# A four-lane graph network on one core: third norm's sum left in PSUM, small steps moved between engines, and all turn lists laid out anew

## The edit

- t3 writes its sum back into PSUM bank 1 of the lane, where bn3, sv and x3 read it; before it went to the SBUF tile `tmp`. The exponential, which writes that bank, now waits for x3.
- s8, the scaled scores, is a step of GpSimd in place of VectorE.
- The shift of each norm (nb1 to nb4) is two instructions of one column each, with the reciprocal root as a pointer scalar, in place of one instruction of two columns.
- The factor of the last layer, deg / rowsum, is had as the reciprocal of rowsum * (1 / deg); one reciprocal serves deg and its clipped form together.
- The strings of turns of all engines are new, and some steps change places within a lane. In the string of PE, a lane's Ka and K now stand side by side, with Z many turns behind.

```diff
-STEPS_GP = """aTl, Bel, w_col, xl, xb, rsh, Vl, rs1, x1l, X1l, x1b, X2l, rs2, x2l, x2Tl, rs3, x3l, Al, rs4"""
+STEPS_GP = """aTl, Bel, w_col, xl, rsh, Vl, xb, rs1, x1l, x1b, X1l, X2l, rs2, x2l, x2Tl, rs3, s8, x3l, Al, rs4"""
-TURNS_PE = """00w0000110 0w00102211 010w211222 1113020100 1232002003 1001300112 3311200101 2300113311 3032222001
-    1003221112 2302022012 0003131033 1120233232 3200011330 0123311102 0210022313 0030303111 2200112300
...
+TURNS_PE = """000w000110 0w00010011 1221120010 0112001001 2200200211 w211200120 1001133212 0131100303 3023231122
+    1112232233 0012232320 1101001330 0223322233 0330011233 0033122121 1200113300 3330010011 2230011002
...
-            def normalise(n, dst):
+            def normalise(n, dst, source=tmp):
...
-                        last = nc.scalar.activation(dst[q][:, t, :], tmp[q][:, t, :], ACT.Identity,
+                        last = nc.scalar.activation(dst[q][:, t, :], source[q][:, t, :], ACT.Identity,
...
             def exponential(q, it):
+                act.wait_ge(*after("x3", q, it))
                 act.wait_ge(*after("leaky", q, it))
...
-                    nc.vector.scalar_tensor_tensor(col(q, NB), mv(q)[:, :, 0], -1.0, col(q, RS), ALU.mult, ALU.mult)\
-                        .then_inc(dv_done[q], 1)
+                    for t in range(T):
+                        last = nc.vector.tensor_scalar(col(q, NB)[:, t:t + 1], mv(q)[:, t, 0:1], col(q, RS)[:, t:t + 1],
+                                                       -1.0, ALU.mult, ALU.mult)
+                    last.then_inc(dv_done[q], 1)
...
-                nc.vector.reciprocal(col(q, RDEG), col(q, DEGC)).then_inc(dv_done[q], 1)
+                nc.vector.reciprocal(col(q, RRAW, 2), col(q, DEG, 2)).then_inc(dv_done[q], 1)
...
-                nc.vector.scalar_tensor_tensor(tmp[q][:, :, :], bank[q][1], 0.0, cur[q][:, :, :],
+                nc.vector.scalar_tensor_tensor(bank[q][1], bank[q][1], 0.0, cur[q][:, :, :],
...
-                    last = nc.vector.scalar_tensor_tensor(hid[q][:, t, :], tmp[q][:, t, :], 0.125, v_row[:, :],
+                    last = nc.vector.scalar_tensor_tensor(hid[q][:, t, :], bank[q][1][:, t, :], 0.125, v_row[:, :],
...
-            def s8(q, it):
-                own(q, "sv", it)
-                dve.wait_ge(*after("rs3", q, it))
-                nc.vector.tensor_tensor(col(q, S8), col(q, SRAW), col(q, RS), ALU.mult).then_inc(dv_done[q], 1)
...
-                nc.vector.reciprocal(col(q, RREC), ps[q][:, :, F]).then_inc(dv_done[q], 1)
+                nc.vector.tensor_tensor(col(q, QINV), ps[q][:, :, F], col(q, RRAW), ALU.mult).then_inc(dv_done[q], 1)
...
-                nc.vector.tensor_tensor(col(q, QQ), col(q, RREC), col(q, DEG), ALU.mult).then_inc(dv_done[q], 1)
+                nc.vector.reciprocal(col(q, QQ), col(q, QINV)).then_inc(dv_done[q], 1)
...
-                "bn3": statistics("t3", WHOLE), "aggr3": aggregate("bn3", WHOLE), "nb3": shift(3),
+                "bn3": statistics("t3", WHOLE, banks1), "aggr3": aggregate("bn3", WHOLE), "nb3": shift(3),
...
+            def s8(q, it):
+                pool.wait_ge(*after("sv", q, it))
+                own(q, "rs3", it)
+                nc.gpsimd.tensor_tensor(col(q, S8), col(q, SRAW), col(q, RS), ALU.mult).then_inc(gp_done[q], 1)
```

More of the change, by code:

```diff
@@ L18 @@
 LEAST = 1.2e-38
[L21 to L26, removed]
+ONCE_SP = """dW1, dbet, dw0, dW2, db1, dgam, dc2, da, dWT, dc1, dC1, dC3, db2, dw, dc3, dC2"""
+TURNS_SP = """w a0 w x0 a1 w w w w w w x1 w w w a2 w w w w w x2 a3 x3 t0 b0 a0 t1 b1 x0 o0 a1 t2 b2 x1 o1 t3 b3 a2 x2 o2
+    t0 b0 a3 x3 o3 t1 b1 a0 x0 o0 t2 b2 a1 x1 o1 t3 b3 a2 x2 o2 t0 b0 a3 x3 o3 t1 b1 a0 x0 o0 t2 b2 a1 x1 o1 t3
+    b3 a2 x2 o2 t0 b0 a3 x3 o3 t1 b1 a0 x0 o0 t2 b2 a1 x1 o1 t3 b3 a2 x2 o2 t0 b0 a3 x3 o3 t1 b1 a0 x0 o0 t2 b2
+    a1 x1 o1 t3 b3 a2 x2 o2 t0 b0 a3 x3 o3 t1 b1 a0 x0 o0 t2 b2 a1 x1 o1 t3 b3 a2 x2 o2 t0 b0 a3 x3 o3 t1 b1 a0
+    x0 o0 t2 b2 a1 x1 o1 a2 t3 b3 x2 o2 a3 x3 o3 t0 b0 t1 b1 t2 b2 t3 b3 o1 o0 o2 o3"""
 STEPS_PE = """Ka, K, Z, U1a, U1, U0, hT0, hT1, Pa, Pm, Pb, ya, y, Z1a, Z1, X1a, X1, S2a, S2, X2a, X2, S3a, S3, o3a, o3,
@@ L29 @@
 ONCE_PE = """sums, sums2, vT"""
-TURNS_PE = """00w0000110 0w00102211 010w211222 1113020100 1232002003 1001300112 3311200101 2300113311 3032222001
[11 rows of a table removed]
[L42 to L46, removed]
[9 rows of a table removed]
-    0331213001 2223331331 3203122333 0012130022 1233220312 1333113321 2030220121 1330133022 2123021233 33330123"""
@@ L57 @@
-STEPS_DV = """HT, Be, dmax, drec, Dn, Kl, Zl, Upre1, Upre0, hTl0, hTl1, bnh, aggrh, V, t1, bn1, aggr1, nb1, Z1l, S2l, S3l,
-    degc, t2, bn2, aggr2, x2B, nb2, GTl, rdeg, u, t3, bn3, aggr3, sv, nb3, s8, leaky, A, Rl, rrec, q, t4, bn4,
-    aggr4, nb4"""
-ONCE_DV = """g2, W1l, b2half, centre, W2h, W2l, bb, wsub, va, vs, cWT, vrow, vsum, vc"""
-TURNS_DV = """00w0000ww1 w1w0w0w022 10110100ww 01ww231232 210w02w011 01122w1021 1122332310 3301000000 2331002232
[15 rows of a table removed]
-    1201321233 3333"""
-STEPS_GP = """aTl, Bel, w_col, xl, xb, rsh, Vl, rs1, x1l, X1l, x1b, X2l, rs2, x2l, x2Tl, rs3, x3l, Al, rs4"""
@@ L79 @@
-ONCE_GP = """C1l, C2l, C3l, WTl, wl"""
-TURNS_GP = """00001111w0 222w01w02w 20333w1031 3001210011 0201202010 3123120000 2013013122 3123111031 0202023302
[5 rows of a table removed]
-    2023331222 1320231230 1033332332 1122003130 2233121330 1232120313 2302123330 123"""
+TURNS_PE = """000w000110 0w00010011 1221120010 0112001001 2200200211 w211200120 1001133212 0131100303 3023231122
[11 rows of a table added]
+    2331103131 3310222223 0301333002 1113122223 333"""
+STEPS_SC = """aTh, BHh, BHl, xh, Kh, Zh, hTh0, h, hTh1, Vh, x1, x1h, Z1h, X1f, X1h, S2h, X2f, X2h, S3h, x2, x2h, x2Th,
+    GTh, P1c, x3, tanh, x3h, exp, Ah, Rh, out"""
@@ new lines @@
+ONCE_SC = """W1h, C1h, C3h, C2h, WTh, wh"""
+TURNS_SC = """w000001110 1w2w1000w0 12w322w201 0121030031 3000021122 1001100120 1130001030 0221132131 0220310200
[9 rows of a table added]
+    2303311220 2013323303 3113221023 3320203111 0233223313 2110333132 1220002033 0213301113 2122212333 32331023"""
+STEPS_DV = """HT, Be, dmax, drec, Dn, Kl, Zl, Upre1, Upre0, hTl0, bnh, aggrh, hTl1, V, t1, bn1, aggr1, nb1, Z1l, S2l, S3l,
+    degc, t2, x2B, bn2, aggr2, rdeg, nb2, GTl, u, t3, bn3, aggr3, sv, nb3, leaky, A, Rl, qinv, q, t4, bn4,
+    aggr4, nb4"""
@@ new lines @@
+ONCE_DV = """W1l, g2, centre, W2h, W2l, b2half, bb, cWT, wsub, va, vs, vrow, vsum, vc"""
+TURNS_DV = """00w110000w 0w0w0www00 100111022w 1w00101w02 222w131110 3210111221 0200000010 w22ww20210 0000033332
[14 rows of a table added]
+    1202030003 3133033123 1011122232 2102130303 2332130011 3132101222 1232023333 33"""
+STEPS_GP = """aTl, Bel, w_col, xl, rsh, Vl, xb, rs1, x1l, x1b, X1l, X2l, rs2, x2l, x2Tl, rs3, s8, x3l, Al, rs4"""
+ONCE_GP = """C1l, C2l, C3l, WTl, wl"""
+TURNS_GP = """00001111w2 0ww0022w02 3001w33011 3011100102 2200100212 1012200300 1123311323 2123311011 2230022030
[6 rows of a table added]
+    3212123323 31023"""
@@ L223, in mv, with col @@
             return small[q][:, 0:2 * T].rearrange("p (t s) -> p t s", t=T)
-        def col(q, n):
-            return small[q][:, 2 * T + T * n:2 * T + T * n + T]
-        RS, CNT, BE, DMAX, DREC, DN, DEG, DEGC, RDEG, RREC, QQ, S8, NB, SRAW = range(14)
+        def col(q, n, columns=1):
+            return small[q][:, 2 * T + T * n:2 * T + T * (n + columns)]
+        RS, CNT, BE, DMAX, DREC, DN, DEG, DEGC, RRAW, RDEG, QINV, QQ, S8, NB, SRAW = range(15)
         def f32(t):
@@ L262, in graph_layers @@
         x2_home = per_lane(lambda q: crossed[q].rearrange("p (a c b) -> p c a b", a=S, b=B))
+        banks1 = [bank[q][1] for q in range(LANES)]
         def play(turns, steps, once, step_of):
@@ L740, in _ @@
                 "exp": exponential, "x1": normalise(1, cur),
-                "x2": normalise(2, cur), "x3": normalise(3, cur), "out": normalise(4, hid)})
+                "x2": normalise(2, cur), "x3": normalise(3, cur, banks1), "out": normalise(4, hid)})
         @block.vector
@@ L887, in hidden_statistics, with statistics @@
                 last.then_inc(dv_done[q], 1)
-            def statistics(before, which):
+            def statistics(before, which, source=tmp):
                 def step(q, it):
@@ L892, in step @@
                     for t in range(T):
-                        last = nc.vector.bn_stats(st(q, which)[:, t, 0:6], tmp[q][:, t, :])
+                        last = nc.vector.bn_stats(st(q, which)[:, t, 0:6], source[q][:, t, :])
                     last.then_inc(dv_done[q], 1)
@@ L1006, in attention, with r_over_deg @@
                 nc.vector.tensor_tensor(A_[q], bank[q][1], a_buf[q][:, :, :], ALU.mult).then_inc(dv_done[q], 1)
-            def r_inverse(q, it):
+            def r_over_deg(q, it):
                 dve.wait_ge(*after("O", q, it))
-                nc.vector.reciprocal(col(q, RREC), ps[q][:, :, F]).then_inc(dv_done[q], 1)
```

(16 more changed lines are left out.)

## What the kernel has to compute

```
x = ln(x + L0(x, adj)); x = ln(x + L1(x, adj)); x = ln(x + L2(x, adj)); x = ln(x + L3(x, adj))
L0: H = (adj != 0); two hypergraph convolutions  Dn * (H @ (Be * (H^T @ (x @ W^T)))) + b,
    with relu and a layer norm between, plus x
L1: three GCN layers  adj @ (x @ W) + b, relu after the first two
L2: deg = sum(adj, -1); agg = (adj @ x) / max(deg, 1e-6); relu(concat(x, agg) @ W.T)
L3: s = (x @ w) @ a; A = tanh((s_i + s_j) / 8) * 8; A = where(A >= 0, A, 0.1 * A)
    A = exp(A) * adj; A = A / sum(A) * sum(adj); out = (A @ x) @ w
```

## Baseline

| what | before |
|---|---|
| time, median of 3 runs | 924.28 us (920.55 to 924.72) |
| the profiled execution: its time, its span | 922.11 us, 920.3 us |
| PE busy | 878.3 us (95%) |
| VectorE (DVE) busy | 766.5 us (83%) |
| ScalarE (ACT) busy | 667.5 us (73%) |
| GpSimd (POOL) busy | 622.1 us (68%) |
| mean granted TensorE clock | 0.986 |
| longest chain by engine | PE 52%, DVE 28%, ACT 14%, issue 4%, POOL 1% |

### Profiler output for the unedited kernel

How to read it: one execution, slowest core, us unless ns; L and a number is a source line. 1 busy time by engine, 2 the same in 40 slices (tenths; PEclk the granted TensorE clock), 3 DMA queues, 4 the chain that set the end, 5 groups by cost and what they waited for, 6 DMA issues and landing times.

```text
span 920.3 us, 18580 instructions
## 1 busy us (share of the span) xinstructions
PE 878.3 (95%) x6762; PEld 843.2 (92%) x6762; DVE 766.5 (83%) x2167; ACT 667.5 (73%) x1319; POOL 622.1 (68%) x694
## 2 busy tenths in 40 slices
PE   7999899999999999999999999999999999989985
PEld 6899799999999999999999999999999999989975
DVE  5967888888898888898888898888888888877776
ACT  4757687777777777778787777787777777676674
POOL 4956576766776766676766677776667676675663
PEclk8999999999999999999999999999999999999987
DMA  7001111111111111111111111111111111111011
GB/s 239 14 24 36 46 38 57 58 58 47 39 43 47 58 59 46 48 35 47 59 58 58 36 45 37 58 59 58 47 36 37 57 58 59 36 46 36 24 46 47
DMA packets 51710, 46.82 MB, mean 51 GB/s; under 512 B 3363, under 2 KB 47139, under 8 KB 51619
## 3 DMA queue, kind: packets, MB, share of 16 engines
q1 hardware_dynamic: 51618, 45.63, 15.9%
HBM read 28.84 MB, written 16.78 MB: 50 GB/s over the span
## 4 chain that ended last, share of the span: by engine, by line
PE 52%; DVE 28%; ACT 14%; issue 4%; POOL 1%; DMA 0%; ACTq 0%; SPq 0%; POOLq 0%; DVEq 0%
PE ps L364 43%; DVE hid L990 6%; PE ps L552 4%; DVE stats L886 4%; ACT hid L623 3%; DVE stats L893 3%; DVE ps L975 3%; PE ps L483 3%; ACT hid L704 2%; DVE hid L929 2%; DVE tmp L981 2%; ACT op_high L685 2%; DVE K_low L860 2%; ACT aT_high L630 1%; DVE small L902 1%
## 5 line engine op out<-in xcount | busy, mean ns | idle before, releaser
L1071 POOL TENSOR_TENSOR rows_low<-cur,rows_high 128x512 fp32r<-128x512 f32 x128 | 160.4, 1254 | 120.9 <-ACT rows_high L640 117.2
L1148 POOL TENSOR_TENSOR small<-small,minus_half 128x2 f32<-128x2 f32 x160 | 116.3, 727 | 120.5 <-DVE small L902 120.2
L685 ACT ACTIVATE op_high<-ps 128x512 fp32r<-128x512 f32 x160 | 92.6, 597 | 111.1 <-PE ps L364 106.4
L623 ACT ACTIVATE cur<-tmp,small 128x256 f32<-128x256 f32 x192 | 104.9, 596 | 62.1 <-DVE small L910 61.9
L1071 POOL TENSOR_TENSOR op_low<-hid,op_high 128x512 fp32r<-128x512 f32 x96 | 124.8, 1301 | 16.1 <-ACT op_high L647 12.9
L867 DVE TENSOR_TENSOR op_low<-ps,op_high 128x512 fp32r<-128x512 f32 x160 | 106.8, 681 | 21.2 <-ACT op_high L685 18.0
L893 DVE BATCH_NORM_STATS2 stats<-tmp 128x6 f32<-128x256 f32 x256 | 95.8, 417 | 2.2
L647 ACT ACTIVATE op_high<-hid 128x512 fp32r<-128x512 f32 x96 | 60.6, 632 | 26.1 <-DVE hid L929 24.1
L990 DVE SCALAR_TENSOR_TENSOR hid<-tmp,v_row 128x256 f32<-128x256 f32 x64 | 66.2, 1069 | 0.0
L640 ACT ACTIVATE rows_high<-cur 128x512 fp32r<-128x512 f32 x96 | 60.5, 630 | 1.0
L695 ACT ACTIVATE hid<-ps,c_t 128x256 f32<-128x256 f32 x128 | 53.5, 474 | 9.6 <-PE ps L364 9.6
(11 more groups left out here) (179 smaller groups left out, 3023.7 us busy)
## 6 DMA issues: line engine op xcount, KB each, us to landing
adj<-in_adjT_dram SPq DMA_DIRECT2D x32, 256.0 KB, 2.7
cur<-in_x_dram SPq DMA_DIRECT2D x32, 256.0 KB, 2.7
blocks<-hid SPq DMA_DIRECT2D x32, 256.0 KB, 2.1
hid<-blocks SPq DMA_DIRECT2D x32, 256.0 KB, 2.7
out_dram<-hid SPq DMA_DIRECT2D x32, 256.0 KB, 2.1
tmp<-in_C_dram SPq DMA_DIRECT2D x3, 256.0 KB, 8.4
raw_W<-in_W2T_dram SPq DMA_DIRECT2D x1, 512.0 KB, 4.0
raw_W<-in_W1T_dram SPq DMA_DIRECT2D x1, 512.0 KB, 5.8
```

The costliest lines, as they stand in the source:

```text
L623: last = nc.scalar.activation(dst[q][:, t, :], tmp[q][:, t, :], ACT.Identity, bias=col(q, NB)[:, t:t + 1], scale=col(q, RS)[:, t:t + 1])
L685: nc.scalar.activation(op[q][0][:, :, :], bank[q][0], ACT.Copy).then_inc(sc_done[q], 1)
L1071: return nc.gpsimd.tensor_tensor(dst, whole, f32(high), ALU.subtract)
L1148: nc.gpsimd.tensor_tensor(col(q, RS), mv(q)[:, :, 1], minus_half[:, :], ALU.pow)\
```

## Forecast, written ahead of the run

The prediction took TensorE to bound the kernel, with only its idle time to win. From 924.3 us it took 14.9 for Z's wait and 1 for op_high, and added 2 for new small waits: 910 us, range 898 to 925.

## Measured

Faster: a run takes 3.2% less time than it did.

The changed kernel takes 893.14 us (median of 4 runs, 892.89 to 895.85); the kernel before, 923.91 us on the same chip. The ratio is 0.968, with a 95% interval of 0.965 to 0.9711: 30.8 us saved, more than twice the 14 us forecast and outside the range.

The account below looks back on a forecast made before the run.

Parts of the forecast that it names:

- What bounds the kernel: TensorE, busy 134.91 of 138 us in the steady stretch; only its idle time, 42 us over the span, can go.
- The wait for K's low part: On TensorE, Z waits because too few turns follow K; the new string's some seven turns remove it: minus 14.9 us.
- The size of that wait: Z's wait on TensorE for K's low part: 14.9 us in 25 waits of at most 0.6.
- The small edits hardly count: Shifts on VectorE cost an estimated 10 us more off TensorE's path; s8 leaves VectorE (4.9 us), costing GpSimd 23 us.
- the start: Start of the kernel: nothing gained, since the few dependent steps set its length.
- The way to the other side: s8 on GpSimd queues and takes 727 ns, s_row up to 1.8 us later: 932 us; slower by over 0.5% 0.14.

## Afterwards

### Why the prediction was wrong

**The main cause.** VectorE instructions with both tensors in SBUF stood still for the rest of a GpSimd instruction on 128x512 tensors that was running when they came up. In the kernel before, the largest were the raw scores, 1069 ns each where 399 are enough. K opens a lane's round on TensorE, Z is the lane's next product and needs K's low part from VectorE. That low part stood behind the raw scores in VectorE's queue, and TensorE waited for it 25 times in 32 graphs. With the old turns kept and only the sum moved to PSUM, the kernel took 900.9 us, 23 of the 31 us. TensorE was then busy for all of 138 us in the steady stretch, as in the changed kernel. In the new order other steps of the same kind decide: with the shift and the gate factor put back to two tensors in SBUF, the changed kernel took 931.3 us.

**What bounds the kernel: right in the main.** The prediction had TensorE as the bound and only its idle time to win. Its instructions stayed 6762, and in the steady stretch the idle time went from 3.1 of 138 us to 0. But its busy time fell too, by 8.5 us (878.3 to 869.8): idle time as the profile lists it was not all that could go.

**The wait for K's low part: the right wait, the wrong reason.** The prediction said that too few turns stand between K and Z, and that the new strings cure this and so bring 14.9 us. This step failed: the prediction's sum had nearly its whole gain from the strings, and alone they gave none. With the new strings alone the kernel took 934.0 us, 1.2% slower than before. The weight load's wait for K's low part did fall, from 20.0 to 5.3 us, but 29.1 us of waits opened at a later product, P1, which needs another low part of VectorE. With the old strings and the sum in PSUM the wait fell from 20.0 to 0.2 us with no turn moved. The prediction also misread the old string: four turns of two other lanes stand between K and Z, not two of one, and seven in the new. It asked what stands between two products on TensorE, and not what the awaited instruction itself stood behind. VectorE's timeline answers that: dmax, the step that opens the way to K's low part in VectorE's queue, starts when a raw score of 1.50 us is over.

**The size of that wait.** The prediction took 14.9 us from the row of the products, about 0.6 us a wait. The weight load ahead of them had waited 20.0 us, 0.8 a time; a graph took 27.4 us before and 26.5 with the sum in PSUM alone, 26.4 after the whole change.

**"The small edits hardly count": wrong.** This is the other step that failed. The prediction put the shift at an estimated 10 us more work off TensorE's path (it is 18 us, 24.2 to 42.4) and gave the gate factor no term. With these two undone in the changed kernel it took 931.3 us, 38 us more, and 29.4 us of waits stood at P1. In the new turns 32 of 128 shifts and 26 of 32 factors are then held up by a GpSimd instruction on 128x512 and take about 1 us more each, some 55 us of VectorE's time (53.1 and 27.7 us, where 160 ns each would be 20.5 and 5.1). Written with one tensor and a pointer scalar, with one tensor from PSUM, or as the reciprocal of a single tensor, they do not wait: the shift's two instructions take 207 ns each (221 at most), the factor's two steps 159 and 157.

**The new turns: worth it only with the edits.** Alone they cost 10 us. With the small edits and the sum still in SBUF the kernel took 901.3 us, with the wait for K's low part at 3.6 us; so the distance of Z from K does help once VectorE's tiny steps are not held up, and the shares of the single parts do not add up. With all edits in, new turns and s8 on GpSimd together saved 11 us (904.4 to 893.1): about half of it before the first s_row, the product that spreads the scores (81.6 to 76.2 us), the rest in small amounts over the graphs. The prediction took nothing from the start; against the kernel before, the first s_row came 3.5 us earlier (79.7 to 76.2). Which turns do that was not tried. s8's move was worth under 1 us while shift and factor were held up (932.1 against 931.3); without that it was not tried alone.

**The way to the other side: did not come.** The prediction feared that the scaled scores, s8, would take 727 ns on GpSimd, the price of the root of the same size, and delay s_row. s8 took 195 ns; the root's price is not that of a product.

**What the page of the chip has.** The Trainium skill, page "SBUF — State Buffer", section "SBUF: two separate sides", says that VectorE and GpSimd share a pair of SBUF ports as an exclusive lock, for VectorE instructions with two SBUF inputs among others, and that whoever starts first keeps it for the whole instruction. These traces agree as to GpSimd's instructions on 128x512 tensors: all 51 raw scores that were held up in the kernel before ended 278 to 286 ns after one, and all 58 such shifts and factors 13 to 22 ns after one. They do not agree for the root, a GpSimd instruction on 128x2 that also reads SBUF, and there the measurement decides: with the new strings alone 32 raw scores began while a root of 0.77 to 0.88 us was running and ended 0.20 to 0.21 us before it, none over 421 ns. No run took the GpSimd instructions away. What shows the lock are these ends, and the 53 raw scores of the changed kernel that lie wholly inside a 128x512 instruction of GpSimd, read one tensor from PSUM and take at most 421 ns.

### What to carry to other kernels

Compare instructions of one kind and size in the page's groups. Where one takes twice as long as its like and both its tensors lie in SBUF, lay it against GpSimd's timeline, and look at its median and maximum too: a tiny step that is fast in this order may be slow in the next. Give such a step one tensor from PSUM or a pointer scalar in place of a tensor before reordering anything. Follow a wait one step further than the engine named: what did the awaited instruction stand behind in its own queue?

### What the runs showed of the hardware

- A 128x2 instruction of VectorE, 160 ns at the median of the kernel before, took up to 1298 ns there when both its tensors lay in SBUF beside a GpSimd instruction on 128x512; the wait is booked as busy time, so no list of waits shows it.
- Two fp32 tensors in SBUF cost nothing by themselves: the fastest raw score before took 374 ns, the median with one tensor in PSUM 400 ns.
- It goes the other way too: in the changed kernel GpSimd's addition of a bias (128x512), which follows while VectorE's leaky step is at work, takes 1.73 to 1.75 us 26 of 32 times, and 1.28 to 1.31 us the other six.
- The changed kernel still has a step that is held up. The leaky step, which reads SBUF twice, went from a mean of 745 to 1110 ns, and the 28 that were held up end 546 to 549 ns after a GpSimd instruction:

```profile
L1001 DVE SCALAR_TENSOR_TENSOR hid<-hid 128x512 f32<-128x512 f32 x32 | 35.5, 1110 | 37.3 <-ACT hid L722 37.2
```

TensorE stays full in the steady stretch all the same; what a faster leaky step would be worth was not tried.
